# First keys, queries and maxima of an attention stage loaded in the solving stretch ahead of it, with VectorE's hops in another order

### What does this kernel compute?

```python
logits = jnp.einsum('bhqd,bhkd->bhqk', q, k) * scale
probs = jax.nn.softmax(logits + causal_mask, axis=-1)
L = jnp.eye(s, dtype=probs.dtype) - jnp.tril(probs, -1)
rhs = jnp.diagonal(probs, axis1=-2, axis2=-1)[..., None] * v
A = jax.scipy.linalg.solve_triangular(L, rhs, lower=True)
```

### What was edited?

There are two parts.

First, for every block behind the first, the first batch's keys and the first two batches' queries and maxima are loaded in the `solve_block` ahead of the `attend` that uses them. SP does it behind the loading of the rows of the first step of sub-block 2, and waits for the end of sub-block 1's rows first, since these keys overwrite the `Pn` of sub-blocks 0 and 1. `attend` then leaves these loads out, and PE waits on semaphores that live across the stages.

Second, DVE's `add_before` is divided. The scaling comes first in a sub-block (`scale_probs`), `keep_rows` follows, then the earlier blocks' term, and behind this the turn for the next sub-block.

```diff
+            if I >= 0:
+                def next_loads(sp):
+                    for half in range(2):
+                        load_keys(sp, I + 1, 0, half, Kst[0], k_stack, pre_keys[half])
+                    for b in range(2):
+                        load_queries(sp, I + 1, b, Qmax[b], Qexp[b], q_stack, max_dram, pre_queries[b])
...
             for b in range(B):
                 free(b - 2, NSLOT // 2)
-                load_keys(b, 0)
+                if b or not fetched:
+                    load_keys(sp, I, b, 0, Kst[b % 2], k_stack, keys_in[b % 2][0])
                 free(b - 2, NSLOT)
-                load_queries(b)
-                load_keys(b, 1)
+                if b >= 2 or not fetched:
+                    load_queries(sp, I, b, Qmax[b % 2], Qexp[b % 2], q_stack, max_dram, queries_in[b % 2])
+                if b or not fetched:
+                    load_keys(sp, I, b, 1, Kst[b % 2], k_stack, keys_in[b % 2][1])
...
                 steps.load_rows(sp, k)
+                if next_loads and k == tiles[2].start:
+                    sp.wait_ge(row_done, 2 * ops)
+                    next_loads(sp)
...
-            def add_before(c):
+            def scale_probs(c):
                 for g in range(per_sub * c, per_sub * (c + 1)):
...
+            def add_before(c):
                 add_term(c, before[:, :, 0:HD].rearrange("p q d -> p d q"))
+                if c + 1 < NSUB:
+                    turn_before(c + 1)
...
+            turn_before(0)
             for c in range(NSUB):
-                turn_before(c)
+                scale_probs(c)
                 if c:
                     keep_rows(c - 1)
                 add_before(c)
```

More of the change, by code:

```diff
@@ L973, in _, with query_loads, load_keys, load_queries @@
                 nc.gpsimd.memset(Qmax[0][:, :, :], 0.0)
+        pre_keys = [sem(f"pre_keys{half}") for half in range(2)]
+        pre_queries = [sem(f"pre_queries{b}") for b in range(2)]
         for I in range(-1, LT):
-            attend(nc, I, A, vT_dram, ident, Kst, Qmax, Qexp, k_stack, q_stack, max_dram, mx, mxp, mxT,
+            attend(nc, I, pre_keys, pre_queries, A, vT_dram, ident, Kst, Qmax, Qexp, k_stack, q_stack, max_dram, mx, mxp, mxT,
                    masks, identb, Ed, Eoff, Apos, one, RT, bank, big, send_rest)
             if I >= 0:
-                solve_block(nc, I, Ed, RT, before, rZ, Pn, prod, later, term, A, Apos, ident, bank, big[3], steps)
-def attend(nc, I, A, vT_dram, ident, Kst, Qmax, Qexp, k_stack, q_stack, max_dram, mx, mxp, mxT, masks,
+                def next_loads(sp):
[3 more added lines that the diff above has]
+                        load_queries(sp, I + 1, b, Qmax[b], Qexp[b], q_stack, max_dram, pre_queries[b])
+                solve_block(nc, I, next_loads if I + 1 < LT else None, Ed, RT, before, rZ, Pn, prod, later, term, A, Apos, ident, bank, big[3], steps)
+def query_loads(I):
+    return 2 * (2 * (I >= 0) + (I + 1 < LT))
+def load_keys(sp, I, b, half, Kst, k_stack, done):
+    slots = slice(half * NSLOT // 2, (half + 1) * NSLOT // 2)
+    keys = min(I + 2, LT) * P
+    sp.dma_start(Kst[:, slots, 0:keys], k_stack[b, :, :, slots, 0:keys].rearrange("h r s t -> (h r) s t")).then_inc(done, 16)
+def load_queries(sp, I, b, Qmax, Qexp, q_stack, max_dram, done):
+    for hh in range(2):
+        r = slice(64 * hh, 64 * hh + ROWS)
+        if I >= 0:
+            sp.dma_start(Qexp[r, hh::2, :], q_stack[b, hh, :, :, I * P:(I + 1) * P]).then_inc(done, 16)
+            sp.dma_start(Qexp[64 * hh + ROWS:64 * hh + ROWS + 3, hh::2, :],
+                         max_dram[b, hh].rearrange("s p q -> p s q")).then_inc(done, 16)
+        if I + 1 < LT:
+            sp.dma_start(Qmax[r, hh::2, :], q_stack[b, hh, :, :, (I + 1) * P:(I + 2) * P]).then_inc(done, 16)
+def attend(nc, I, pre_keys, pre_queries, A, vT_dram, ident, Kst, Qmax, Qexp, k_stack, q_stack, max_dram, mx, mxp, mxT, masks,
            identb, Ed, Eoff, Apos, one, RT, bank, big, send_rest):
@@ L991, in attend @@
     scale = float(HD) ** -0.5
-    n_loads = 2 * (2 * now + ahead)
+    n_loads, fetched = query_loads(I), I >= 1
     keys_now, keys_ahead = (I + 1) * P, (I + 2) * P
@@ L1109, in _ @@
                 for s in range(NSLOT):
+                    half = 2 * s // NSLOT
                     if s == 0:
-                        pe.wait_ge(queries_in[b % 2], 16 * n_loads * (b // 2 + 1))
+                        if fetched and b < 2:
+                            pe.wait_ge(pre_queries[b], 16 * sum(query_loads(i) for i in range(1, I + 1)))
+                        else:
+                            pe.wait_ge(queries_in[b % 2], 16 * n_loads * (b // 2 + 1 - fetched))
                     if s % (NSLOT // 2) == 0:
-                        pe.wait_ge(keys_in[b % 2][2 * s // NSLOT], 16 * (b // 2 + 1))
+                        if fetched and b == 0:
+                            pe.wait_ge(pre_keys[half], 16 * I)
+                        else:
+                            pe.wait_ge(keys_in[b % 2][half], 16 * (b // 2 + 1 - (fetched and b % 2 == 0)))
                     if now:
@@ L1180, in turn_probs, with solve_block @@
     return last
-def solve_block(nc, I, Ed, RT, before, rZ, Pn, prod, later, term, A, Apos, ident, bank, wide, steps):
+def solve_block(nc, I, next_loads, Ed, RT, before, rZ, Pn, prod, later, term, A, Apos, ident, bank, wide, steps):
     k0 = I * steps.N // LT
```

14 lines of the change are left out of this document (removed).

### What does the profiler show before the change?

One profiled execution on the slowest core, in us unless ns is written; L12 is line 12 of the kernel. 1 busy time (PEld: TensorE's weight loads), 2 busy tenths in 40 slices (PEclk: granted clock), 3 DMA queues, 4 the chain that ended last, 5 costly groups with the idle time before them and its releaser, 6 DMA issues. The chain is left out here.

```text
span 1377.1 us, 29569 instructions
## 1 busy us (share of the span) xinstructions
PE 969.1 (70%) x10741; PEld 766.2 (56%) x10762; DVE 900.3 (65%) x3559; ACT 464.2 (34%) x1066; POOL 343.4 (25%) x390
## 2 busy tenths in 40 slices
PE   5377499990647044976769986869987777987754
PEld 5165399980512023665646565746656665776643
DVE  5656272224779244988768888868878981048967
ACT  2233244434224101421125521135531126941215
POOL 1277155550027262012210012210002130002231
PEclk9997699995569577976779977779986698987777
DMA  9398598846116874510025411033421005421108
GB/s 219 47 204 225 135 253 228 234 133 164 33 34 197 267 179 107 150 42 21 25 70 128 106 44 40 26 96 111 120 67 43 17 29 149 142 57 34 31 30 235
DMA packets 241824, 153.95 MB, mean 112 GB/s; under 512 B 80432, under 2 KB 226096, under 8 KB 241424
## 3 DMA queue, kind: packets, MB, share of 16 engines
q1 hardware_dynamic: 232528, 133.04, 37.6%
q0 software_dynamic: 9152, 19.02, 4.2%
HBM read 96.76 MB, written 55.24 MB: 110 GB/s over the span
## 5 line engine op out<-in xcount | busy, mean ns | idle before, releaser
L1157 DVE TENSOR_REDUCE mx<-banks 128x1 f32<-128x384 f32 (+3 forms) x352 | 203.0, 635 | 67.3 <-PE banks L1088 54.6
L1329 DVE TENSOR_TENSOR prod<-A,Kst_Pn 128x8 f32<-128x8 f32 (+30 forms) x992 | 180.9, 224 | 0.6
L1335 DVE TENSOR_REDUCE A<-prod 128x4 f32<-128x8 f32 (+30 forms) x992 | 175.9, 219 | 0.0
L1137 ACT ACTIVATE Eoff<-banks 128x256 f32<-128x256 f32 (+2 forms) x192 | 114.9, 598 | 101.2 <-PE banks L1073 92.1
L800 POOL DMA_INDIRECT o_dram<-step_o,step_to x80 | 82.5, 1032 | 261.5 <-ACT step_o L789 249.3
L1071 PE MATMUL banks<-Qexp,Kst_Pn 128*128 128x256 bf16 x640 | 115.1, 282 | 36.4 <-DMA Qmax<-q_stack 29.5
L1139 ACT ACTIVATE Ed<-banks 128x256 f32<-128x256 f32 x256 | 98.0, 383 | 110.9 <-PE banks L1073 110.9
L1084 PE MATMUL banks<-masks,identb 128*128 128x128 bf16 (+2 forms) x352 | 89.1, 253 | 61.1 <-DMA Qmax<-q_stack 51.0
L1269 POOL TENSOR_TENSOR A<-A,Kst_Pn 128x256 f32<-128x256 f32 x16 | 19.3, 1205 | 428.1 <-DVE Kst_Pn L1299 428.1
L1088 PE MATMUL banks<-Kst_Pn,Qmax 128*128 128x128 bf16 (+3 forms) x491 | 115.2, 305 | 0.0
L782 ACT ACTIVATE step_h<-banks 128x512 f32<-128x512 f32 x80 | 47.4, 597 | 178.6 <-PE banks L756 178.5
(11 more groups left out here) (197 smaller groups left out, 1808.9 us busy)
## 6 DMA issues: line engine op xcount, KB each, us to landing
Kst_Pn<-k_stack SPq DMA_DIRECT2D x32, 512.0 KB, 4.1
rows_dram<-blank SPq DMA_DIRECT2D x12, 858.0 KB, 12.0
e_w<-in_L_w1T_dram SPq DMA_DIRECT2D x39, 256.0 KB, 2.8
e_w<-in_L_w2T_dram SPq DMA_DIRECT2D x39, 256.0 KB, 3.4
Qmax<-q_stack SPq DMA_DIRECT2D x64, 96.0 KB
Qexp<-q_stack SPq DMA_DIRECT2D x64, 96.0 KB
Kst_Pn<-k_stack SPq DMA_DIRECT2D x16, 384.0 KB, 4.4
step_xt<-rows_dram SPq DMA_DIRECT2D x40, 132.0 KB, 2.2
```

The source lines that it names most:

```text
L1137: nc.scalar.activation(Eoff[:, n % 4, 0:I, :, :].rearrange("p j h q -> p (j h q)"), big[n % n_big][:, 0:I * 2 * P], ACT.Exp, scale=scale)
L1157: nc.vector.tensor_reduce(out, logits, AX_X, ALU.max, negate=True).then_inc(max_done, 1)
L1329: nc.vector.tensor_tensor(prod[:, ds, 0:r + 1], A[:, ds, k0:k0 + r + 1], Pn[:, c * SUB + r:c * SUB + r + 1, 0:r + 1].broadcast_to([P, HD / ...
L1335: nc.vector.tensor_reduce(A[:, ds, k0 + r], prod[:, ds, 0:r + 1], AX_X, ALU.add).then_inc(row_done, 1)
```

### How long did it take before?

| | |
|---|---|
| median of three runs | 1378.62 us |
| the profiled execution | 1379.12 us, of which its span is 1377.1 us |
| busy, share of the span | PE 70%, weight loads 56%, DVE 65%, ACT 34%, POOL 25% |
| DMA | 153.95 MB, 112 GB/s over the span |
| granted TensorE clock, mean | 0.815 |

### Did it help?

New time over old: 0.9940, so faster.

The changed kernel takes 1371.24 us (median of six runs, 1369.03 to 1372.14) against 1379.06 for the kernel before in the same call: a ratio of 0.9940, 95% interval 0.9923 to 0.9957. It is faster by 7.8 us, and 1371 had been forecast. The profiled execution took 1369.03 us with a span of 1367.0.

The account below looks back on a forecast made before the run. Bound: a chain of dependent VectorE rows in the solves, TensorE and VectorE in turn in the attention stages. Sum: 1379.12 - 16.87 (loads) + 11.84 (transpose) - 4.5 (hops) + 1.5 (instructions) = 1371.1, forecast 1371 us; range 1363 to 1377.

Parts of the forecast that it names:

- The loads leave the attends: Starts of attend(1) to (3): TensorE starts 5.84, 6.16 and 4.87 us sooner with its operands in place, 16.87 us.
- may give back some tenths, counted as nothing: Attend starts: TensorE idles less ahead of its first matmuls, which may gain some tenths at the granted clock; priced at nothing.
- The second transpose: Sub-block 0 of four solves: added transpose (1.910 to 2.544 us) and reciprocal cost 2.96 us each time, 11.84 us.
- The hops: Twelve hops: TensorE's wait behind VectorE's copy falls by 0.45 us each, 5.4 us, taken as 4.5.
- a slower first turn: The turn that took 1.05 us will probably start at the low clock after more VectorE work in sub-block 0, 0.86 us slower.
- Instructions under the loads: Later sums in the second hop of three solves: TensorE's instruction packets share DMA engines with the loads, 1.5 us.
- half a packet's time: Price of instruction supply under the loads in the second hop: 0.5 us for each of three hops.
- the 6 of a whole backlog: Upper case in the second hop: an instruction packet waits for all data queued ahead, some 6 us.
- rival 2: Later sums, second hop of three stretches: instructions wait behind the loads, 18 us in place of 1.5, 1387.6 us; chance 0.12.
- rival 3: Solves: SP's queue brings the step's rows late, 4.5 us in (1), about 3.3 in (2), 1379 us; chance 0.10.
- rival 4: Attends: TensorE's wait moves to another operand and only VectorE's cost is left, 1386.4 us; chance 0.06.
- rival 1: Solves: the reorder costs little, with transpose at 1.910, hops giving 5.4 and instructions unhindered, 1366.1 us, or 1363; chance 0.22.

Follow-up runs that it names:

- both comparisons: New VectorE order against the former one, without the loads (hops 128.8 to 122.7) and with them (132.1 to 126.0).
- a busy end: Changed kernel plus unread TensorE multiplies at each solve's end, four before the last sub-block's turn of rows and two behind it: 1368.05 us.
- the loads after the hop: Changed kernel with its early loads issued later, behind the third sub-block's first row and the steps' next two blocks of rows: 1369.05 us.
- the 12 DMAs: Changed kernel with the next attend's twelve query and maxima loads (ten before the last block) issued again into unread tiles: 1378.15 us.
- the last five kernels: Idle multiplies before turns and at solve ends, in four variants of the changed kernel (1345.52, 1351.00, 1348.57, 1346.04 us) and in the kernel before (1369.56).

### Why was the prediction right, point by point?

- **The loads leave the attends: -16.87 predicted, -15.1 measured.** The mechanism is shown by the three brackets, and by the attends of the kernels with one part each (271.2 with the loads, 287.6 with the order). The step that failed is "may give back some tenths, counted as nothing": the sign was wrong. The three stages fell by 4.70, 5.54 and 4.85 us, 1.14, 0.62 and 0.02 less than priced. TensorE's matmuls run at the low clock for 1.6 and 1.3 us longer than before in the first two, and for 0.3 shorter in the third; at half speed that costs 0.8, 0.65 and -0.15 us (an estimate). TensorE also starts 0.19 to 0.20 us into the stage and not 0.04, another 0.15 each. Together this is the shortfall to within 0.2 us a stage. The run with a busy end took 5.2 us out of the attends by the clock alone.
- **The second transpose: +11.84 predicted, +10.3 measured.** It took 2.15 to 2.18 us, between the 1.91 and the 2.53 that I chose from, and beside L1206 each time. TensorE's work as such doesn't explain that, nor does DMA traffic: beside the later sums and the loads the same transpose took 1.95 (653.92 above). No run took L1206 away, so what lengthens it stays open. The rule of the Trainium skill ("SBUF — State Buffer", SBUF: two separate sides) is that TensorE never holds VectorE up; the transpose beside the later sums agrees, and for the one beside L1206 no run here decides.
- **The hops: -4.5 predicted, -6.1 measured in both comparisons.** 5.5 is the wait behind the copy, where 5.4 had been worked out and lowered to 4.5 for a slower first turn. In `solve_block(1)` that turn did become slower, 1.89 us, as it was already in the other three, and the copy's wait still fell by the whole 5.5. In the kernel with the order only, the waits for instructions fell by 1.2 us as well (25.9 to 24.7). What gave the other 0.6 isn't settled.
- **Instructions under the loads: +1.5 predicted, +3.3 measured.** The stall was expected in this place, and the run with the loads after the hop shows it; half a packet's time was too little. Between kernels of the same order, the waits for instructions in the four second hops grow by 2.8 us with the loads in the new order (4.9 to 7.7) and by 3.4 in the old (5.4 to 8.7), so nearly all of the 3.3 lies there: 0.3 us in `solve_block(0)`, 0.9 to 1.1 in `(1)`, 1.6 to 2.0 in `(2)` and nothing in `(3)`, which loads nothing ahead. The rule cited from the Trainium skill ("DMA: Bandwidth & Descriptors", Queues, rings and completion order) agrees as far as this goes: 2.0 us at most in a hop, not the 6 of a whole backlog.
- **Rivals.** Instructions behind the loads (rival 2) needed 3.2 us a hop and had 2.0 at most. SP's queue (rival 3) delayed no row, by the bracket and by the 12 DMAs that it took to make it late. Its sum counts 384 KB for each half of the keys in `solve_block(1)`; they are 512 KB (128x2048 in SP's order), so that 1.79 MB are loaded there, and even this made nothing late. The wait did not move to another operand (rival 4). The reorder isn't cheap (rival 1): 5.1 us by itself.

That the total was so close is luck, since errors of both signs cancelled: the first rows were priced 1.5 too high and the hops' gain 1.6 too low, against 1.8 too much for the attends and 1.8 too little for the instructions.

### What carries over to other kernels?

Price a moved block of work in both places apart. A wait removed at a stage's start can give less than its bracket if TensorE then starts at the low clock: 15.1 us here of 16.9, and 20 with the clock held up. Loads put beside a run of short instructions can lengthen their stalls. A reorder that shortens a chain of hops has to be set against what it puts where nothing covers it; here 2.58 us in front of four stretches outweighed twelve gains of 0.5. Where TensorE idles ahead of a stage, idle work sized from the row of that very instruction can hold its clock; here it took 5.2 us out of three stages. But look at what else it moves before the clock gets the credit: of the 9 us that idle work gave the kernel before, 8 lay in three hops in which a stop for instructions fell away.

### What did the runs show of the hardware?

- The turn of eight 128x128 f32 transposes took 1.04 to 1.09 us at a granted clock of 1.00, 1.89 to 1.97 at 0.50, and times between where the clock changed within it. With idle multiplies of 0.88 us in the gaps ahead, all 16 turns ran in 1.04 to 1.09 in each of the last five kernels.
- The same transpose on VectorE (128x1024 f32) took 2.52 to 2.55 us at a solve's start, 2.15 to 2.18 at its new place and 1.92 to 1.96 in a hop of the changed kernel, there beside TensorE's later sums and with or without the loads.
- The later sums stop for instructions at fixed places of TensorE's program, 15 times and about 26 us in twelve sums of 256 matmuls. Two stops of one sum lie 128 matmuls (with as many weight loads) apart. Idle multiplies ahead move the stops, by two matmuls for each, and with them the hops that stop twice. A stop grew by up to 2.0 us beside 1.4 to 1.8 MB of loads.
